# Mask rows of the second attention loaded in two parts, and a new written order on each engine of a two-layer decoder

## The diff under test

The mask rows of a stack are no longer loaded whole in front of its pieces. Each stack's mask comes in two parts, each as soon as the heads (or batches) whose buffer it takes over are done; the first part for group 0 is put between the K copies and the V writes of the last pair. The pieces themselves keep their order. Projection 10 of a pair moves one tick forward (from tick 4 to 3 of its 8), projection 11 from tick 7 to 6. On TensorE, ScalarE and VectorE the fixed steps of a tick stand in another order, the mid, late and tail steps get other places, and the lists of what is left after the last tick are reordered.

```diff
         PJ = (((0, 1), (), ()), ((2,), (3,), ()), ((4,), (5,), ()),
-              ((6, 7), (), (8, 9)), ((10,), (), ()), ((), (), ()),
-              ((), (), ()), ((11,), (), ()))
+              ((6, 7), (), (8, 9, 10)), ((), (), ()), ((), (), ()),
+              ((), (11,), ()), ((), (), ()))
...
-        plan("pe", "mid", 0, "15.2:0 16.12:3 18.1:4 18.3:5 19.0:7 19.7:8 21.8:12 22.2:13 24.0:18 24.9:19 25.3:20 "
-             "25.4:21")
+        plan("pe", "mid", 0, "15.5:0 17.0:3 17.10:4 18.0:5 19.0:7 19.10:8 21.9:12 22.2:13 23.14:18 25.6:19 25.6:20 "
+             "26.14:21")
...
-        plan("dve", "late", 3, "56.11:0 58.10:4 60.2:6 61.0:7 64.3:10 66.6:12 67.12:14 70.9:16")
+        plan("dve", "late", 3, "56.12:0 59.8:4 60.3:6 62.0:7 64.1:10 66.5:12 69.3:14 71.2:16")
...
-            "dve": (("ln", 1), ("rot", 0), ("whole", 2), ("norm", 1), ("decay", 0), ("product", 3), ("add", 0),
-                    ("rot", 1), ("norm", 2), ("decay", 1), ("quant", 0), ("add", 1), ("whole", 3), ("norm", 3),
-                    ("quant", 1), ("plus", 2), ("product", 4), ("product", 5), ("plus", 3), ("whole", 4),
-                    ("ln3", 0), ("whole", 5), ("product", 6), ("product", 7), ("whole", 6), ("plus", 4),
+            "dve": (("ln", 1), ("rot", 0), ("norm", 1), ("whole", 2), ("decay", 0), ("product", 3), ("add", 0),
+                    ("rot", 1), ("whole", 3), ("norm", 2), ("plus", 2), ("decay", 1), ("quant", 0), ("add", 1),
+                    ("norm", 3), ("plus", 3), ("quant", 1), ("product", 4), ("product", 5), ("ln3", 0),
+                    ("whole", 4), ("whole", 5), ("product", 6), ("product", 7), ("whole", 6), ("plus", 4),
...
+            def mask_rows(h, keys, queries):
+
+                for i, x, cols in ((0, Kst[h], keys), (1, Qst[h], queries)):
+                    for a, z in cols:
+                        sp.dma_start(x[EDGE:P].rearrange("p n t -> p (n t)")[:, a:z], later[i, :, a:z])\
+                            .then_inc(s(f"stack_in{h}"), 16)
+
+            def mask_half(h, at):
+
+                o = 2048 * at
+                mask_rows(h, ((o, o + 2048),) + (((4096, 6144),) if at == 0 else ()),
+                          ((2048, 4096),) if at == 0 else ((0, 2048), (4096, 6144)))
+
+            def pieces(h):
                 cols = slice(B0[h] * P, (B0[h] + N[h]) * P)
-                sp.wait_ge(*((s("sk_done"), 24), (s("sk_done"), NQ), (s("pv_done"), NQ))[h])
-                for i, x in enumerate((Kst[h], Qst[h])):
-                    sp.dma_start(x[EDGE:P].rearrange("p n t -> p (n t)"), later[i, :, 0:H * N[h] * P])\
-                        .then_inc(s(f"stack_in{h}"), 16)
                 for hi_or_lo, slot, src in (("kp_hi", 0, kph), ("kp_lo", 1, kpl)):
...
             for p in range(NPAIR):
...
+                if p == 3:
+                    sp.wait_ge(s("sk_done"), NQ - 12)
+                    mask_half(0, 0)
                 for h in range(2):
                     sp.wait_ge(*((pj_free[1], 6 * (p - 1) + 5 + h) if p else (s("vn_in"), 2 * h + 2)))
                     sp.dma_start(v_piece[2 * p + h].rearrange("n (t c) d -> (n t) (c d)", t=8), v_half(h))\
                         .then_inc(s(f"v_out{h}"), 16)
...
+            sp.wait_ge(s("sk_done"), NQ - 8)
+            mask_half(0, 1)
+            pieces(0)
+            sp.wait_ge(s("sk_done"), NQ - 4)
+            mask_half(1, 0)
+            sp.wait_ge(s("pv_done"), 24)
+            mask_rows(2, ((0, 4096),), ((0, 2048),))
+            sp.wait_ge(s("sk_done"), NQ)
+            mask_half(1, 1)
+            pieces(1)
+            sp.wait_ge(s("pv_done"), NQ)
+            mask_rows(2, (), ((2048, 4096),))
+            pieces(2)
...
@@ -989,42 +1016,40 @@
             for t in range(T1 + TICKS1):
                 run(t, 0)
+                project_next(t, 0)
+                run(t, 1)
                 queries1(t - T1)
-                run(t, 1)
-                project_next(t, 0)
                 run(t, 2)
+                turn1(t - T1)
+                run(t, 3)
+                keys1(t - T1)
+                run(t, 4)
                 if t < NQ:
                     scores_k(t)
-                run(t, 3)
+                run(t, 5)
...
```

More of the change, by code:

```diff
@@ L265, in decoder @@
-        plan("pe", "late", 3, "57.1:0 58.13:3 59.6:4 60.2:6 61.0:7 65.14:11 66.5:12 68.4:13 69.3:14 69.3:15 71.12:16 "
+        plan("pe", "mid", 0, "15.5:0 17.0:3 17.10:4 18.0:5 19.0:7 19.10:8 21.9:12 22.2:13 23.14:18 25.6:19 25.6:20 "
+             "26.14:21")
+        plan("pe", "mid", 1, "27.0:0 28.6:3 28.11:4 29.0:5 30.1:7 30.3:8 32.0:12 32.4:13 37.0:18 37.12:19 38.0:20 "
+             "38.5:21")
+        plan("pe", "mid", 2, "39.0:0 40.9:3 40.14:4 41.9:5 44.1:7 44.8:8 48.0:12 48.4:13 53.0:18 54.2:19 54.3:20 "
+             "55.8:21")
@@ L266, in decoder @@
+        plan("pe", "late", 3, "57.3:0 58.4:3 59.2:4 60.10:6 61.2:7 65.4:11 66.0:12 68.5:13 70.0:14 71.0:15 71.2:16 "
              "72.0:17")
         plan("pe", "tail", "kv", "58.0:0")
-        plan("pe", "tail", "turn", "72.6:0")
+        plan("pe", "tail", "turn", "71.0:0")
         plan("pe", "tail", "q", "73.6:0")
[L270 to L273, removed]
@@ L274, in decoder @@
-        plan("act", "mid", 2, "38.3:0 40.2:2 40.7:3 40.7:4 42.2:6 42.4:7 46.4:11 47.8:12 49.0:14 51.4:17 53.1:18 53.4:19 "
-             "53.4:20")
-        plan("act", "late", 3, "57.0:0 57.3:2 57.8:3 62.5:9 64.7:11 66.1:12 67.8:13 69.0:14 69.3:15 70.3:16 73.3:17")
-        plan("act", "tail", "kv", "57.3:0")
-        plan("act", "tail", "turn", "71.4:0")
-        plan("dve", "mid", 0, "14.9:0 17.9:5 18.4:7 19.4:8 19.4:9 21.10:13 22.1:15 24.0:19 24.9:20 25.1:21")
-        plan("dve", "mid", 1, "27.4:0 29.6:5 30.2:7 30.7:8 30.10:9 33.2:13 33.4:15 36.6:19 37.5:20 37.5:21")
@@ L281, in decoder @@
-        plan("dve", "mid", 2, "39.0:0 41.6:5 42.3:7 44.8:8 46.0:9 48.8:13 49.2:15 55.0:19 55.4:20 55.9:21")
-        plan("dve", "late", 3, "56.11:0 58.10:4 60.2:6 61.0:7 64.3:10 66.6:12 67.12:14 70.9:16")
[L283 to L288, removed]
+        plan("act", "mid", 0, "15.3:0 15.5:2 17.2:3 17.4:4 17.8:6 18.8:7 21.0:11 21.3:12 21.8:14 23.6:17 24.0:18 24.6:19 "
+             "25.2:20")
@@ new lines, in decoder @@
+        plan("act", "mid", 1, "26.7:0 27.5:2 27.8:3 28.2:4 29.0:6 29.2:7 30.5:11 31.0:12 32.0:14 34.8:17 36.0:18 36.2:19 "
+             "36.4:20")
+        plan("act", "mid", 2, "38.1:0 38.2:2 39.1:3 40.3:4 42.0:6 43.6:7 46.3:11 47.2:12 48.2:14 51.1:17 53.0:18 54.0:19 "
+             "55.1:20")
+        plan("act", "late", 3, "56.1:0 56.2:2 58.1:3 62.2:9 65.0:11 65.2:12 69.0:13 70.0:14 71.0:15 71.2:16 73.0:17")
+        plan("act", "tail", "kv", "57.3:0")
+        plan("act", "tail", "turn", "71.8:0")
@@ new lines, in decoder @@
+        plan("dve", "mid", 0, "14.10:0 17.4:5 17.8:7 19.3:8 19.5:9 21.11:13 22.1:15 24.12:19 25.6:20 26.7:21")
+        plan("dve", "mid", 1, "27.0:0 28.6:5 29.4:7 29.7:8 29.7:9 32.3:13 32.6:15 37.1:19 37.4:20 37.9:21")
+        plan("dve", "mid", 2, "37.11:0 41.12:5 42.8:7 44.9:8 45.1:9 48.10:13 49.0:15 54.6:19 55.7:20 55.7:21")
+        plan("dve", "late", 3, "56.12:0 59.8:4 60.3:6 62.0:7 64.1:10 66.5:12 69.3:14 71.2:16")
+        plan("dve", "tail", "kv", "57.1:0")
+        plan("dve", "tail", "ln", "68.0:0")
@@ L289, in decoder @@
+        plan("dve", "tail", "norm", "70.3:0")
+        plan("pool", "mid", 0, "70.0:0 72.0:2 72.0:9 72.0:15 72.0:18")
+        plan("pool", "mid", 1, "72.0:0 72.0:2 72.0:9 72.0:15 72.0:18")
+        plan("pool", "mid", 2, "72.0:0 72.0:2 72.0:4 72.0:9 72.0:12 72.0:15 72.0:18 72.0:19")
         plan("pool", "late", 3, "72.0:0 72.0:7 73.0:13 73.0:15 73.0:17")
@@ L291, in decoder @@
         TAIL = {
[L292 to L299, removed]
@@ L300, in decoder @@
-            "dve": (("ln", 1), ("rot", 0), ("whole", 2), ("norm", 1), ("decay", 0), ("product", 3), ("add", 0),
-                    ("rot", 1), ("norm", 2), ("decay", 1), ("quant", 0), ("add", 1), ("whole", 3), ("norm", 3),
-                    ("quant", 1), ("plus", 2), ("product", 4), ("product", 5), ("plus", 3), ("whole", 4),
-                    ("ln3", 0), ("whole", 5), ("product", 6), ("product", 7), ("whole", 6), ("plus", 4),
+            "pe": (("scores", 0), ("turn", 1), ("turn_h", 2), ("sum", 0), ("down", 2), ("q", 1), ("scores", 1),
+                   ("turn_h", 3), ("sum", 1), ("x5T", 0), ("down", 3), ("gates", 4), ("x5T", 1), ("gates", 5),
+                   ("gates", 6), ("gates", 7), ("turn_h", 4), ("turn_h", 5), ("down", 4), ("down", 5),
+                   ("turn_h", 6), ("turn_h", 7), ("down", 6), ("down", 7)),
@@ new lines, in decoder @@
+            "act": (("turn", 1), ("turn_h", 2), ("round", 3), ("ln", 1), ("turn_h", 3), ("x5T", 0), ("silu", 4),
+                    ("x5T", 1), ("silu", 5), ("silu", 6), ("round", 4), ("round", 5), ("turn_h", 4), ("silu", 7),
+                    ("turn_h", 5), ("round", 6), ("end3", 0), ("round", 7), ("turn_h", 6), ("end3", 1),
```

(99 more changed lines are left out.)

## What the kernel has to compute

```
x = layernorm(x + L0_attn(x))          # 16 heads of 64, softmax(q k^T / 8) v, then wo
x = layernorm(x + L0_xattn(x, ctx))    # one head of 128, softmax
x = layernorm(x + L0_ffn(x))           # (x We + be) * max of softmax(x Wg + bg)
x = layernorm(x + L1_attn(x))          # 16 heads of 8, causal softmax, then W_proj
x = layernorm(x + L1_xattn(x, ctx))    # rotated q, k; scores times a decay mask, no softmax
x = layernorm(x + L1_ffn(x))           # silu(gate) * up, down; 8-bit activations, ternary weights
```

## Where the time went without the edit

| | |
|---|---|
| time, median of 3 runs | 285.85 us (284.55 to 286.84) |
| profiled execution, its time | 287.07 us |
| its span | 285.3 us |
| busy PE / DVE / ACT / POOL | 82% / 70% / 54% / 21% |
| chain that ended last | PE 47%, DVE 25%, DMA 8%, ACT 6%, issue 6%, SyncE's queue 6% |
| DMA | 29.15 MB, mean 102 GB/s |

### Profiler output for the unedited kernel

How to read it: one execution, slowest core, us unless ns; L and a number is a source line. 1 busy time by engine, 2 the same in 40 slices (tenths; PEclk the granted TensorE clock), 3 DMA queues, 4 the chain that set the end, 5 groups by cost and what they waited for, 6 DMA issues and landing times.

```text
span 285.3 us, 6881 instructions
## 1 busy us (share of the span) xinstructions
PE 232.6 (82%) x2662; PEld 186.8 (65%) x2662; DVE 200.9 (70%) x535; ACT 153.7 (54%) x288; POOL 61.2 (21%) x108
## 2 busy tenths in 40 slices
PE   1869889989899999997994979979998887765442
PEld 1737767879698896986873847757765755453221
DVE  2695996479855989756443547567777878778896
ACT  4983765385737866463544125645643266551372
POOL 4698000000003001030212031443520101011133
PEclk9959999999999999999998689999999999987555
DMA  6265496147763471044979917920040000000002
GB/s 190 105 147 186 100 241 254 62 105 165 208 186 104 102 167 76 3 124 92 247 194 155 231 28 153 187 68 2 15 107 0 3 3 0 2 0 0 0 10 64
DMA packets 28495, 29.15 MB, mean 102 GB/s; under 512 B 19248, under 2 KB 24496, under 8 KB 27184
## 3 DMA queue, kind: packets, MB, share of 16 engines
q1 hardware_dynamic: 28464, 28.72, 39.6%
HBM read 18.49 MB, written 6.03 MB: 86 GB/s over the span
## 4 chain that ended last, share of the span: by engine, by line
PE 47%; DVE 25%; DMA 8%; ACT 6%; issue 6%; SPq 6%; POOL 1%; POOLq 0%; DVEq 0%
DVE arena L1305 7%; DMA k_piece<-VN 4%; PE PS L665 4%; SPq L390 4%; ACT arena L1056 3%; PE PS L799 3%; PE PS L589 3%; PE PS L692 3%; PE PS L782 2%; PE PS L633 2%; DMA arena<-q_piece 2%; PE PS L779 2%; PE PS L780 2%; PE PS L610 2%; DVE arena L1480 2%
## 5 line engine op out<-in xcount | busy, mean ns | idle before, releaser
L1305 DVE TENSOR_TENSOR arena<-PS,arena 64x512 f16<-64x512 f32 x64 | 44.1, 690 | 9.8 <-ACT arena L1056 8.5
L1056 ACT ACTIVATE arena<-PS 64x512 f16<-64x512 f32 x64 | 37.8, 591 | 11.7 <-PE PS L620 10.6
L494 POOL TENSOR_SCALAR shift<-mv 128x3 f32<-128x3 f32 (+2 forms) x12 | 2.9, 241 | 161.4 <-DVE mv L1357 161.4
L1145 ACT ACTIVATE PT<-PS 128x512 f32<-128x512 f32 x32 | 19.0, 594 | 19.9 <-PE PS L783 19.5
L1442 DVE TENSOR_REDUCE rowmax<-PS 128x4 f32<-128x512 f32 x32 | 21.7, 682 | 10.8 <-PE PS L783 10.7
L618 PE MATMUL PS<-xh,w0l 128*128 128x256 f32 x64 | 20.8, 324 | 7.8 <-DVE w0l L1296 5.7
L665 PE MATMUL PS<-V,PT 128*64 128x68 f32 x512 | 22.7, 232 | 3.0 <-issue 1.8
L1310 DVE TENSOR_REDUCE rowmax<-PS 128x4 f32<-128x512 f32 x32 | 21.7, 683 | 2.9 <-PE PS L634 2.5
L1069 ACT ACTIVATE PT<-PS 128x512 f32<-128x512 f32 x32 | 19.0, 595 | 8.7 <-PE PS L649 7.6
L647 PE MATMUL PS<-arena 128*128 128x128 f16 x128 | 23.3, 221 | 0.1
L649 PE MATMUL PS<-MR,En 128*128 128x128 f16 x128 | 23.1, 219 | 0.0
(11 more groups left out here) (229 smaller groups left out, 631.7 us busy)
## 6 DMA issues: line engine op xcount, KB each, us to landing
arena<-later SPq DMA_DIRECT2D x4, 1152.0 KB, 10.7
arena<-arena SPq DMA_DIRECT2D x8, 512.0 KB, 5.4
v_piece<-VN SPq DMA_DIRECT2D x8, 512.0 KB, 3.0
V<-v_piece SPq DMA_DIRECT2D x64, 64.0 KB, 2.5
V<-later SPq DMA_DIRECT2D x2, 768.0 KB, 10.9
arena<-k_piece SPq DMA_DIRECT2D x4, 192.0 KB, 4.8
arena<-q_piece SPq DMA_DIRECT2D x4, 192.0 KB, 6.0
q_piece<-VN SPq DMA_DIRECT2D x6, 96.0 KB, 5.7
```

The costliest lines, as they stand in the source:

```text
L1056: m = fn(dst[:, a], src[a * 64:(a + 1) * 64], ACT.Copy)
L1305: m = tt(lower[:, a], src[a * 64:(a + 1) * 64], upper[:, a], ALU.subtract)
```

## Forecast, written ahead of the run

It took TensorE as busy 28.93 of 35 us from 122 to 157 us, and the last 55.3 us as VectorE's. 285.85 - 3.4 - 2.2 is about 280.5; with part given back, 281.0 us, range 276.0 to 286.5.

## On the chip

Change in run time: -3.4%.

| | before | after |
|---|---|---|
| time, median of 4 runs each | 285.5 us | 275.22 us (274.5 to 275.77) |
| profiled execution, its time / span | 287.07 / 285.3 us | 275.69 / 272.7 us |
| mean granted TensorE clock | 0.922 | 0.949 |

The ratio is 0.9655, interval 0.9601 to 0.9709: 3.45% faster, and the medians are 10.3 us apart. The forecast was 281.0, with 276.0 as its lower end.

The account below looks back on a forecast made before the run.

Parts of the forecast that it names:

- The mask ahead of the key pieces makes TensorE wait 3.4 us, and the change ends that.: First query stack of the second attention: the whole group 0 mask delays the key pieces; the 3.4 us wait goes.
- the forecast places: Group 0 keys and queries: about a tick later, near 137 us; stacks in by about 147, TensorE there near 153.
- Those 3.4 us fall out of the time.: TensorE, 122 to 157 us: the stack wait counts in full, 3.4 us off the kernel time.
- The clock gives back half of at most 4.4 us, 2.2 in the sum: TensorE clock, 157 to 180 us: 0.81 granted; undoing gives at most 4.4 us, half counted because layer-norm chains also set it.
- The new written order counts as nothing in the tail, has no term elsewhere, and part of the gain is given back in it.: VectorE's last 55.3 us: new order counted as nothing, uncertainty some 3 us; part given back moves about 280.5 to 281.0.
- The V loads start earlier.: Last projection of a pair one tick forward: V loads start earlier too; no size given.
- The way to slower: half a mask ahead of the last V writes holds V.: Half mask (1.2 MB) delays V, TensorE waits some 5.5 us, clock drops there: 289 us; slower by over 1%: 0.15.
- The tail.: Last 55.3 us, VectorE's with 45.83 us busy: new order counted as nothing, uncertainty some 3 us.

## Afterwards

### Why the prediction was right in direction and too small

The main cause: between 122 and 175 us TensorE stood three times for inputs that were not there yet (1.8 us for V, 3.4 for the first query stack of the second attention, 2.0 for a layer norm), and with the last two of these waits its clock ran at 1.2 GHz for 10 us; after the change the three waits are gone and the clock of that stretch is full. By its end 8.9 of the 12.6 us between the profiled spans are gained. Another 1.9 us go with a stop of TensorE near 190 us, whose cause is open. The kernel went from 285.5 to 275.22 us. About half of that comes from the transfers (mask in parts and the two earlier projections, which let V be loaded earlier, together in the old order: 280.16 us), and the other half from the written order, most of it from the new places of the steps of batches 3 to 5 between the two attentions (with these added: 276.95 us).

- *The mask ahead of the key pieces makes TensorE wait 3.4 us, and the change ends that.* Right. The key pieces are read 4.9 us after they are issued instead of 10.9, and no wait for a stack is left. Of the forecast places, the pieces came sooner than said: issued at 133.5 to 134.5 us, not a tick later and near 137 but earlier than before (135.9 to 137.1). The last of the four stack loads was issued by 142.3 us and took some 5 us to land, which fits the 147 that had been said, and TensorE came to the stacks at 152.1 (153 had been said).
- *Those 3.4 us fall out of the time.* Only in part, and this step hid the larger half. With the mask in parts alone the time fell by 1.15% (3.3 us of 285.5), though 3.4 us of waiting had gone from that place, and with them 6.8 us at the low clock and the stop near 190 us: TensorE came earlier to the transposes of batches 3 to 5, and a wait of 1.1 us for their second layer norm appeared beside the old one of 2.0 us for the third. With the mask in parts added to the earlier projections nothing more was gained (280.16 against 280.7 us, with intervals of about 0.4% either way). A wait that is taken away lets the next one be seen.
- *The clock gives back half of at most 4.4 us, 2.2 in the sum (which comes to 280.25 where about 280.5 was written).* The size was wrong. From 150 to 175 us the granted clock was 0.80 before and 1.00 after, 10 us at the low level and up to 5 us of loss, all of it undone. But the repair of the transfers did not undo it: with both of them in the old order the clock of that stretch was still 0.86, behind the waits for layer norm (0.93 with either of them alone). It is 1.00 with the new order even where the mask is loaded whole. The chain of layer norm between VectorE and ScalarE was named as the reason to count only half; it is what the new order deals with.
- *The new written order counts as nothing in the tail, has no term elsewhere, and part of the gain is given back in it.* This is the step that failed. On top of both transfers the new order is worth 1.8% of the time before (0.9834 to 0.9655), about 5 us. With the mask loaded whole, the new order and the earlier projections together give 277.09 us, 0.9713 of the time before, where the earlier projections alone give 0.9832. In the old order TensorE comes to the transpose of the third normalisation of batches 3 to 5 in tick 35; in the new one it comes in tick 37 and has attention work in between. For the second normalisation it is the chain that moved: ScalarE's step goes from tick 32 to 30. Putting this group's steps back to the old places in the changed kernel costs about 1.1% (ratio 0.9763 where the change has 0.9655), and brings back both waits with 3.1 us (and another of 1.2 us later); putting them at the new places in the old order, with both transfers, gives 1.3% (0.9834 to 0.9703). What is left of the order's share, from 0.9703 to 0.9655, lies within the intervals of the two runs. It was not taken apart; 1.1 us of it show in the profiles between the 13th and the 29th exp of the second attention, which take 39.9 us with the whole new order, mask in parts or whole, and 41.0 us without it.
- *The V loads start earlier.* Said, and not priced. The row of the gap at 131.7 us names no releaser, and its 1.8 us had no term in the sum. It was a wait for V: the eighth V load landed at 131.61 us. With the two projections one tick earlier alone the gap is gone, and the time falls to 280.7 us, by 1.7%.
- *The way to slower: half a mask ahead of the last V writes holds V.* It did not happen. The first V write was issued at 111.4 us, behind mask rows issued from 107.1 on, and 111.9 before the change; no wait for V is left.
- *The tail.* Right to count nothing: 12.5 us of the profiled gain stand at its first rotation and 12.6 at the end, with 46.3 us of VectorE work in the last 55.3 us against 45.8.

The lower end of the range, 276.0, failed for the same reason: 3 us were allowed for the order in the tail, and none for the order where the largest waits were. The profile before had a row that pointed there, a gap of 1.99 us before the transpose at 167.43 us with the clock low behind it, from 169.1 to 172.5 us.

### What to carry to other kernels

In a kernel whose engines run fixed orders, price a reordering by the list of all gaps of the bounding engine in that stretch, also those that the profile ascribes to "issue", and not by the one gap that a transfer explains: taking one away can bring the engine sooner to the next. Where the transfer and the order are changed together, ask of every gap which of the two ends it. A gap of a microsecond or two on TensorE can cost nearly as much again in clock (up to 1.7 us for 3.4 us at 1.2 GHz here), so it is worth moving a transpose a tick or two behind the chain that feeds it, or the chain ahead of it.

### What the runs showed of the hardware

The clock fell to 1.2 GHz behind rather short gaps of TensorE, and not by their length alone. The gap of 2.0 us before the transpose of the third normalisation stands in the five profiles with the old places of that step, and in each a stretch of 3.4 us at 1.2 GHz begins at most 2.1 us behind it. The gap of 1.07 us before the transpose of the second normalisation had such a stretch behind it with both transfers repaired, and none with the mask in parts alone or with the steps of batches 3 to 5 put back in the changed kernel. The wait for the stack had 6.8 us at the low clock with it before the change (3.4 us of waiting, from 153.26 to 156.68 us), and none with the earlier projections alone (2.7 us, from 150.92 to 153.61). What decides it is not shown. The windows (columns as above), before the change, then with the earlier projections alone:

```profile
155.40:162.30 6.90, 5.58 (x40) 4.89 (x41) 2.57 (x8) 1.71 (x5) 0.00 (x0) 0.51 0.97 228
169.00:172.50 3.50, 3.50 (x15) 2.01 (x13) 2.09 (x5) 1.06 (x3) 0.22 (x1) 0.51 0.09 26
```

```profile
150.00:162.60 12.60, 6.77 (x78) 5.69 (x72) 8.04 (x31) 3.90 (x10) 3.09 (x8) 1.00 0.87 194
162.60:166.10 3.50, 3.50 (x16) 2.44 (x17) 1.16 (x3) 1.12 (x3) 1.00 (x1) 0.51 0.00 0
186.50:190.00 3.50, 3.50 (x29) 2.81 (x29) 1.19 (x3) 1.66 (x5) 1.77 (x2) 0.51 0.02 5
```

The Trainium skill ("TensorE: Matmul & The Clock Gate", section "HAM oscillation — how this bites in real kernels") tells of a wait for a transfer behind which the next work starts at the low clock; here waits for another engine's layer norm did the same.

TensorE also stopped for 1.78 us before 190.35 us between two matmuls of one group, with "issue" as the only reason. The stop is there before the change (1.8 us) and with the earlier projections alone (2.0 us), both with the mask of the third stack loaded whole ahead of it, and at this place the runs that load that mask in parts have none. With the earlier projections alone 3.4 us at the low clock follow it (the last row above), and from the first to the 13th exp of the second attention it takes 25.6 us, against 22.1 with both transfers repaired, where stop and low clock are missing. The stop is also missing in the run with the new order and the mask whole, so the mask alone does not explain it. In both kernels that have it, one 16 KB transfer on the queue "instruction" was under way as it began (187.67 to 188.89 us before the change, where the stop begins at 188.57); such transfers run elsewhere without a stop, so this does not show the cause, which stays open.

The gain in the profiled spans (12.6 us) is larger than that in the medians (10.3 us). Of the difference, 1.1 us come from the profiled execution before, which at 287.07 us lies 1.6 over its median where the one after lies 0.5 over, and 1.2 us from the time outside the span, 1.8 us before and 3.0 after; why that grew is not shown.
